# A deeper ring for the gathered rows, and W loaded straight to the place of its low parts, in a recommender's top tower

**Trace summary.** The page is one execution under the profiler, slowest core; times in us unless marked ns, Lnnn a source line. Parts: engine busy times, 40 slices in busy tenths (PEclk is TensorE's granted clock), DMA queues, the critical chain, the costliest instruction groups (busy, mean ns, idle before and its releaser), DMA issues.

```text
span 195.9 us, 2254 instructions
## 1 busy us (share of the span) xinstructions
PE 158.4 (81%) x765; PEld 136.6 (70%) x765; DVE 111.8 (57%) x205; ACT 103.1 (53%) x196; POOL 109.4 (56%) x122
## 2 busy tenths in 40 slices
PE   0038968969788729989995699999993899999895
PEld 0016756958678607889993498999881698899893
DVE  2449999988787922025776710426748604358721
ACT  2638995954998802035984603236893405345401
POOL 5777777773777887650677774731777750011200
PEclk9999999987999996999999589999999699999999
DMA  5999999221121112210122221110211120000000
GB/s 124 330 369 369 332 426 317 55 57 40 40 54 48 36 40 57 52 41 1 27 54 57 54 54 31 49 40 3 53 52 49 51 57 0 0 0 0 3 0 0
DMA packets 9444, 16.76 MB, mean 86 GB/s; under 512 B 3605, under 2 KB 4121, under 8 KB 9305
## 3 DMA queue, kind: packets, MB, share of 16 engines
q1 hardware_dynamic: 5976, 9.53, 14.5%
q0 software_dynamic: 3456, 7.08, 13.5%
HBM read 16.61 MB, written 0.00 MB: 85 GB/s over the span
## 4 chain that ended last, share of the span: by engine, by line
PE 51%; POOL 14%; DMA 12%; ACT 8%; DVE 7%; issue 7%; ACTq 0%
POOL rows L241 14%; DMA rows<-in_tbl,ids_sb 12%; PE h_ps L567 9%; PE h_ps L568 8%; PE h_ps L569 8%; PE gram_ps L596 6%; PE tp_ps L546 4%; PE h_ps L611 2%; PE h_ps L613 2%; PE h_ps L612 2%; DVE stage_a L424 2%; ACT stage_a L301 2%; DVE y L416 2%; PE gram_ps L670 2%; ACT y L291 2%
## 5 line engine op out<-in xcount | busy, mean ns | idle before, releaser
L241 POOL DMA_INDIRECT rows<-in_tbl,ids_sb x108 | 105.5, 977 | 52.9 <-issue 27.7
L567 PE MATMUL h_ps<-w_hi,e 128*128 128x512 f32 x108 | 54.3, 503 | 0.3 <-DVE e L404 0.3
L404 DVE TENSOR_TENSOR e<-tp_ps,e 128x512 fp32r<-128x512 f32 (+1 forms) x28 | 31.6, 1138 | 37.3 <-ACT e L273 37.0
L546 PE MATMUL tp_ps<-ident,rows 128*128 128x128 f32 x108 | 25.3, 307 | 30.7 <-DMA rows<-in_tbl,ids_sb 26.8
L568 PE MATMUL h_ps<-w_lo,e 128*128 128x512 f32 x108 | 45.4, 420 | 0.0
L273 ACT ACTIVATE e<-tp_ps 128x512 fp32r<-128x512 f32 (+1 forms) x28 | 28.9, 1055 | 31.4 <-PE tp_ps L546 31.3
L569 PE MATMUL h_ps<-w_hi,e 128*128 128x512 f32 x108 | 45.0, 417 | 0.0
L546 PEld LDWEIGHTS tp_ps<-ident,rows 128*128 128x128 f32 x108 | 14.2, 146 | 40.1 <-DMA rows<-in_tbl,ids_sb 23.1
L567 PEld LDWEIGHTS h_ps<-w_hi,e 128*128 128x128 f32 x108 | 33.3, 308 | 2.7 <-DVE e L404 0.6
L568 PEld LDWEIGHTS h_ps<-w_lo,e 128*128 128x128 f32 x108 | 34.0, 315 | 0.7
L569 PEld LDWEIGHTS h_ps<-w_hi,e 128*128 128x128 f32 x108 | 33.2, 307 | 1.0
(11 more groups left out here) (67 smaller groups left out, 133.2 us busy)
## 6 DMA issues: line engine op xcount, KB each, us to landing
stage_a<-in_W_top SPq DMA_DIRECT2D x10, 512.0 KB, 6.2
w_pairs<-in_W_pairs SPq DMA_DIRECT2D x1, 1792.0 KB, 9.2
rows<-in_tbl,ids_sb POOLq DMA_INDIRECT x108, 2.5
y<-in_W_top SPq DMA_DIRECT2D x3, 512.0 KB, 11.1
w<-in_W_top SPq DMA_DIRECT2D x1, 512.0 KB
y<-in_W_top SPq DMA_DIRECT2D x1, 256.0 KB, 4.3
out_y<-stage_a SPq DMA_DIRECT2D x4, 0.5 KB
ids_sb<-in_ids SPq DMA_DIRECT2D x1, 40.5 KB, 3.7
```

Of the source, the lines that this page charges most:

```text
L241: nc.gpsimd.indirect_dma_start(rows[:, n % RING, :], None, tables[f], bass.IndirectOffsetOnAxis(ids_sb[:, t, f:f + 1], 0)).then_inc(rows_l ...
L404: nc.vector.tensor_tensor(features(1, fs[0], fs[-1] + 1), tp_ps[k % 2][:, 0:len(fs), :], features(0, fs[0], fs[-1] + 1), ALU.subtract).the ...
L546: nc.tensor.transpose(tp_ps[k % 2][:, i, :], rows[:, n % RING, :], ident[:, :]).then_inc(transposed, 1)
L567: nc.tensor.matmul(out, hi, w_hi[:, f, :], start=f == 0, stop=False)
```

**Timings so far.**

| what | value |
|---|---|
| median of three runs | 199.52 us (197.75 to 200.28) |
| the profiled execution: its own time | 197.75 us |
| its span in the trace | 195.9 us |
| mean granted clock of TensorE in it (1 is full) | 0.956 |
| PE busy | 158.4 us (81%) |
| VectorE busy | 111.8 us (57%) |
| GpSimd busy | 109.4 us (56%) |
| ScalarE busy | 103.1 us (53%) |
| gathers on GpSimd (L241), 108 | 105.5 us busy, 977 ns each |
| idle time of PE before transposes (L546) | 30.7 us, of which 26.8 us waiting for gathered rows |
| DMA busy, first seven of 40 slices | 5, 9, 9, 9, 9, 9, 9 tenths; 1 or 2 tenths in most after that |

**Computes.**

```python
e = jnp.stack([tbl_0[ids[:, 0]], ..., tbl_26[ids[:, 26]]], axis=1)      # 512 x 27 x 128
interactions = jnp.einsum('bfd,bgd->bfg', e, e)
flat_interactions = interactions[:, TRIU_I, TRIU_J]                     # 351 pairs
z = jnp.concatenate([e.reshape(B, -1), flat_interactions], axis=1)
h = jnp.concatenate([z, dense_ctx], axis=1)                             # 512 x 3823
h = jnp.maximum(h @ W_top1 + b_top1, 0.0)                               # 512 x 512
h = jnp.maximum(h @ W_top2 + b_top2, 0.0)                               # 512 x 256
y = h @ W_top3
```

**Modification.** The ring has 14 places in place of 8. In the first tile GpSimd may be 8 rows ahead of PE's transposes, as before; in the later tiles 12. The W chunks are loaded to the place of `w_lo` (as `w_raw`), all 14 DMAs are issued without a wait, and `w_lo` is written over them. The staging tile goes; `x_full`, `h1T`, `h2T` and `y_row`, which lay in it, get places of their own. The PSUM copies of W go round 5 banks in place of 4, the fifth being `h1_ps[1]`. `x_full` is zeroed at the start in place of between the first gram sums. The DMA of `w_pairs` is issued after the small loads.

```diff
-    RING = 8
+    RING = 14
+    LEAD0, LEAD = 8, 12
-    STAGE_A, STAGE_Y = 10, 6
-    STAGE = STAGE_A + STAGE_Y
+    W_BANKS = 5
...
         w_lo = sb("w_lo", [P, F, H1], f32r)
+        w_raw = sb("w_raw", [P, F, H1], f32, at=home["w_lo"])
...
         def w_ps(c):
-            if c == F - 2:
-                return h1_ps[1][:, :]
             if c == F - 1:
                 return tp_ps[(NQ - 2) % 2][:, :, :].rearrange("p q b -> p (q b)")
-            return gram_ps[:, 512 * (c % 4):512 * (c % 4) + H1]
+            if c % W_BANKS == W_BANKS - 1 or c == F - 2:
+                return h1_ps[1][:, :]
+            return gram_ps[:, 512 * (c % W_BANKS):512 * (c % W_BANKS) + H1]
...
+        def w_ps_free(c):
+            return c if c == F - 2 else c - W_BANKS + 1
...  # SyncE
-                if c >= STAGE:
-                    sp.wait_ge(w_lo_ready, c + n - STAGE)
-                sp.dma_start(stage(c, n),
+                sp.dma_start(w_raw[:, c:c + n, :],
                              W_top1[c * D:(c + n) * D, :].rearrange("(c p) n -> p c n", p=P)).then_inc(w_sem(c), 16)
-            sp.dma_start(w_pairs[:, :, :], W_pairs).then_inc(pairs_loaded, 16)
             sp.dma_start(w2[:, :, :], W_top2.rearrange("(c p) n -> p c n", p=P)).then_inc(small_loaded, 16)
...
+            sp.dma_start(w_pairs[:, :, :], W_pairs).then_inc(pairs_loaded, 16)
...  # GpSimd
-                    if n >= RING:
-                        old_t, old_f = divmod(n - RING, F)
+                    lead = LEAD if t else LEAD0
+                    if n >= lead:
+                        old_t, old_f = divmod(n - lead, F)
                         pool.wait_ge(transposed, old_t * (F + 1) + old_f + 1)
...  # ScalarE and VectorE, split_w
-                    elif c >= 4:
-                        act.wait_ge(w_lo_ready, c - 3)
-                    last = nc.scalar.activation(w_ps(c), stage(c)[:, 0, :], ACT.Copy)
+                    elif c >= W_BANKS:
+                        act.wait_ge(w_lo_ready, w_ps_free(c))
+                    last = nc.scalar.activation(w_ps(c), w_raw[:, c, :], ACT.Copy)
...  # ScalarE, half_a
-                if part == 0 and t == 0:
-                    act.wait_ge(w_lo_ready, F - 2)
...  # VectorE
             nc.vector.memset(e[:, :, :, F:ROWS].bitcast(f32), 0.0).then_inc(pads_ready, 1)
+            nc.vector.memset(x_full[:, :, :], 0.0).then_inc(x_zeroed, 1)
...
-                if t == 1:
-                    nc.vector.memset(x_full, 0.0).then_inc(x_zeroed, 1)
...  # PE, gram
-                        pe.wait_ge(w_lo_ready, F - 2)
+                        pe.wait_ge(w_lo_ready, F - 3)
```

More of the change, by code:

```diff
@@ L35, in dlrm_tower @@
     assert B == NT * P and D == P and CTX < ROWS and H1 == 512 and H2 == 256 and F == 4 * CI - 1 and F <= ROWS
-    assert STAGE_Y * H1 <= NG * GM
     def quad_features(q):
@@ L43, in dlrm_tower @@
         sizes = [("w_hi", F * H1), ("w_lo", F * H1), ("e", 2 * P * ROWS), ("wp", 2 * CI * H1), ("x", 2 * CI * P),
-                 ("y", NG * GM), ("stage_a", STAGE_A * H1), ("w2", HC * H2), ("rows", RING * D), ("ident", P),
+                 ("y", NG * GM), ("x_full", CI * P), ("h1T", H1), ("h2T", MC * P), ("y_row", P), ("w2", HC * H2), ("rows", RING * D), ("ident", P),
                  ("ids_sb", NT * F), ("ctx_sb", NT * CTX), ("b2", 8), ("w3", 8)]
@@ L74, in dlrm_tower @@
         h1 = y[:, 0:H1]
[L75 to L83, removed]
+        x_full = sb("x_full", [P, CI, P], f32)
+        h1T = sb("h1T", [P, HC, P], f32)
+        h2T = sb("h2T", [P, MC, P], f32)
+        y_row = sb("y_row", [1, P], f32)[:, :]
         w2 = sb("w2", [P, HC, H2], f32)
@@ L126, in dlrm_tower @@
         rows_landed = [sem(f"rows_landed{i}") for i in range(RING)]
-        w_landed = [sem(f"w_landed{i}") for i in range(STAGE // PER_DMA)]
+        w_landed = [sem(f"w_landed{i}") for i in range(-(-F // PER_DMA))]
         pairs_loaded = sem("pairs_loaded")
@@ L167, in ctx_ps @@
             return tp_ps[(t * NQ + NQ - 1) % 2][0:CTX, QF - 1, :]
-        def stage(c, n=1):
-            s = c % STAGE
-            return stage_s[:, s:s + n, :] if s < STAGE_A else stage_y[:, s - STAGE_A:s - STAGE_A + n, :]
         def w_sem(c):
-            return w_landed[c % STAGE // PER_DMA]
-        def w_count(c):
-            return 16 * (c // STAGE + 1)
+            return w_landed[c // PER_DMA]
+        def w_ps_free(c):
+            return c if c == F - 2 else c - W_BANKS + 1
         def gram_view(part, b):
@@ L254, in split_w @@
             def split_w(c):
-                act.wait_ge(w_sem(c), w_count(c))
-                last = nc.scalar.activation(w_hi[:, c, :], stage(c)[:, 0, :], ACT.Copy)
+                act.wait_ge(w_sem(c), 16)
+                last = nc.scalar.activation(w_hi[:, c, :], w_raw[:, c, :], ACT.Copy)
                 if c % 2 == 0:
@@ L390, in split_w @@
                 if c % 2 == 1:
[L391 to L394, removed]
+                    dve.wait_ge(w_sem(c), 16)
+                    if c >= W_BANKS:
+                        dve.wait_ge(w_lo_ready, w_ps_free(c))
+                    nc.vector.tensor_copy(w_ps(c), w_raw[:, c, :]).then_inc(w_copied, 1)
                     dve.wait_ge(w_copied, c // 2 + 1)
```

**Effect.** Run time went down by 7.3%.

The changed kernel takes 184.0 us (median of 12 runs, 181.89 to 190.52) against 199.08 us before (median of 12, 195.34 to 201.03). Both kernels have two groups of times (before: near 194 and near 199.5 us; after: near 183.5 and near 188.5 us), and the ratio of 0.927 (95% interval 0.921 to 0.934), which counts only the runs within 1.5% of each kernel's fastest, sets the lower group of after against five runs of before of which four, at 197.75 to 198.2 us, are of its upper group.

What follows compares the result with a forecast made beforehand. PE was taken to bound the kernel, standing still for rows GpSimd gathers too late. Waits of 8.1 us plus 0.81 us zeroing, less 2 us coming back, took 199.5 to 192.6 us; forecast 192.5 us, range 189 to 197 us.

Steps and rivals of the forecast that it cites:

- the ring of 8 fills: At the gram matmuls PE transposes nothing; GpSimd stands 3.15 us at 49 us, 6.94 us at 94 us; PE waits later.
- four more gathers inside the stop: Third and fourth tiles: four more rows of lead give 5 us, so PE's waits of 2.3 and 2.7 us both go.
- the second tile's stop: Second tile: GpSimd's whole stop of 3.15 us goes, and about that much of PE's 5.9 us of waiting for rows.
- 2 us would come back: Transposes that no longer wait for rows run into waits for VectorE's low parts and the moves of the pairs: 2 us.
- The net of 6.9 us: Whole kernel: the saving forecast, 8.9 us of gains less 2 us that come back, taken from 199.5 us.
- the clock, which was left out of the sum: Shorter stops may also keep PE's clock up; named as possible, not counted, no size given.
- The zeroing of x_full: Between the first gram sums: the zeroing leaves the chain, saving 0.81 us.
- W is loaded at once to its place: First tile: no gain expected, since DMA engines are already full through its W loads, hardly held up by the staging.
- 8.1 us of waits: Second to fourth tiles: PE's waits for rows removed, 3.15 us in the second plus 2.3 and 2.7 us.

**Why the prediction was wrong: the direction and the mechanism held, two terms of the sum were missing.**

**The main cause.** The changed kernel is faster because GpSimd may gather 12 rows ahead of PE's transposes in the later tiles. That lead alone, put into the kernel before, gave 184.8 us, and the whole change with the lead put back to 8 gave 199.1 us, where the kernel before is. With VectorE's subtractions on w_pairs spread out, which takes a disturbance of the gathers out of both, the changed kernel took 194.3 us with a lead of 8 and 183.4 us with one of 12: 10.9 us, or about 10 us once the two chips are set against the kernel before beside them.

**What was right.** The prediction said that the ring of 8 fills while PE is at the gram matmuls, that GpSimd's stops there (3.15, 6.94 and 7.10 us in the trace before) turn into waits for rows later in the tile, and that four more gathers inside the stop remove 2.3 and 2.7 us of waiting in the third and fourth tiles. In the trace after, both waits are gone. The price of the second tile's stop held too: with the lead of 8 and the subtractions spread, PE's wait for rows there is 2.9 us, near the 3.15 us of the stop. It also said that 2 us would come back as waits for VectorE's low parts. They came back as 0.8 us in each of the two tiles (1.4 to 2.2 and 1.5 to 2.3 us), so 1.6 us. In the pair of traces with the subtractions spread, whose kernels differ by the lead alone, PE's waits for rows after the first tile fall from 9.6 to 1.0 us, those for the low parts after the first tile rise from 2.2 to 5.3 us, and PE's idle time falls by 5.5 us. The net of 6.9 us that was forecast is near that.

**What failed first: the clock, which was left out of the sum.** The prediction said of PE's clock only that it was not counted. In the traces that were compared it is about half of what the lead gives. With the lead of 12 in place of 8 the same 765 matmuls kept PE busy for 152.6 in place of 158.7 us, 6.1 us less, beside the 5.5 us less of idle time. In the third tile, after five waits of 0.49 to 1.38 us within 6 us, PE's matmuls started 0.43 us apart for 5.7 us, the lower level of its clock (1.2 GHz), where they start 0.24 us apart otherwise (2.4 GHz); with one wait of 2.2 us in their place, this lasted 2.6 us. The granted clock from 130 to 153 us was 0.86 with the lead of 8 and 1.00 with 12. The rows for this term were in the profile before: a granted clock of 0.956 over 195.9 us is 17 us at half speed (twice 0.044 times 195.9), worth up to 8.6 us, and three of the four falls in the clock row come where PE had waited for rows in the second to fourth tiles (near 75, 110 and 155 us):

```profile
PEclk9999999987999996999999589999999699999999
```

The 6.1 us are a figure of one pair of executions. A fall near 45 us, in the first tile, shows up in some executions and not in others; in this pair only the one with the lead of 8 has it, and it makes 1.0 us of the 6.1 us, but the first tile's fifth gram part begins only 0.5 us later for it (52.38 against 51.89 us). Two of the four executions with the lead of 8 had a granted clock of 0.973 in place of 0.956 and were 1.4 to 1.6 us shorter. By the same working they spent about 10 us at half speed, where the lead of 12 spent 3 us, so an estimate of the clock's part in them is 3.5 us. The term left out was worth some 3.5 to 6 us.

The Trainium skill, on the page "TensorE: Matmul & The Clock Gate", section "Part 1: The HAM clock gate", describes this as a gate that PE's activity holds open, with half rate as the state that it falls back to; the two distances between matmuls measured here, 0.43 and 0.24 us, agree with two levels (their ratio is 1.8, where that of the levels is 2).

**What failed second: the second tile.** Its 5.9 us of waiting were cut by the stop of 3.15 us and the rest was left standing, without asking what the rest was. The prediction had GpSimd start a gather every 1.25 us and lose ground in one place of each tile; in the second tile it loses ground in two. The rest was one gather of 4.1 us among gathers of 0.95 us. VectorE splits the seven chunks of w_pairs there in one go of 4.3 us, with both inputs in SBUF. In the traces before and after alike, the gather that begins about 1 us into it is held, and ends 0.82 to 0.83 us after it. With the subtractions spread, PE waited 2.9 us for rows in place of 5.9 us in the kernel before. With the seven subtractions spread over the tile, the kernel before took 194.3 us (four runs, 193.7 to 195.2), and the changed kernel 183.4 us (four runs, 182.6 to 183.6); left as they were, the two kernels took either about the same as that or some 5 us more. So the seven in a row are what makes the two groups. In five traces with the seven in a row, four have a gather of 4 us or more and the fifth has none; the four executions with it took 188.3 to 190.5 us (changed) and 197.8 us (before, and with the lead put back), the one without it 183.8 us (the kernel before with the lead alone). No quick execution of the kernel before or of the changed one as it stands was traced, so that its gather ran free is inferred from these.

That explains the rest of the difference of medians, 15.1 us where the lead gives 10.9 us. Of the 26 runs of the kernel before, 7 lie below 196 us and 19 above; of the 15 of the changed kernel, 7 lie below 185 us and 8 above 187 us. The median before is one of a held gather, and the median of 184.0 us after is, by its time, one without. Lower group against lower group (183.5 against 194 us) and upper against upper (188.6 against 199.5 us) both give 10 to 11 us, and in each kernel the held gather costs about 5 us. Whether the change makes the long gather rarer or the 12 runs fell well is open: in three further runs of the changed kernel on another occasion all three were in the upper group. So these 4 us of the measured gain may be luck. Without them the changed kernel would have taken 188.2 to 189.1 us by an estimate (199.1 less 10.9 or 10 us), which is at the lower end of the forecast range.

The Trainium skill, on the page "SBUF — State Buffer", section "Who interferes with whom", says that a VectorE instruction with two SBUF inputs contends with a GpSimd instruction that reads SBUF, and calls what they share an exclusive lock for which the order of issue decides who waits. The traces agree in kind: a gather reads its row numbers from ids_sb, a tile in SBUF, and the one behind the seven took 4.1 us. They do not show that every such gather waits: some that began within the subtractions took the usual 0.94 us. The same section infers that such subtractions leave the descriptor work of GpSimd's DMAs alone; for gathers the measured 4.1 us decides otherwise.

**What gave nothing.** The zeroing of x_full, 0.81 us in the chain of before, was counted as a gain. With all of the change but the lead, the span was 196.0 us against 195.9 us. The zeroing went, and the first tile's later gram part still began at 52.05 in place of 52.15 us, because another wait for VectorE, 1.25 us before and 1.24 us after, stood behind it. That W is loaded at once to its place gave nothing that can be seen either, as forecast: with the subtractions spread and the lead of 8, the changed kernel took 194.31 us and the kernel before 194.3 us.

**The sum as measured.** Idle time 5.5 us and clock 6.1 us for the lead in the traced pair (11.6 us between the two, 10 to 10.9 us between medians), about 4 us because the median after has no held gather, nothing for W and the zeroing. Forecast were 6.9 us: 8.1 us of waits and 0.8 us for the zeroing, less 2 us that come back.

**What to carry to other kernels.**

A ring is too short when the consumer has a stretch in which it takes nothing from it and waits for the producer afterwards. Compare the producer's pace with those waits: here 2.3 to 3 us of waiting per tile at a pace of 1.25 us a gather, and four more places removed it, although the stops of 6.94 and 7.10 us did not go whole (4.09 and 5.79 us were left). Whether fewer places would do was not measured. When waits of PE are taken away, price them twice, as idle time and as matmuls at the half clock after them; the second can be as large as the first (some 3.5 to 6 us here, beside 5.5 us of idle time), and the profile before shows it as the mean granted clock below one. Look at the single longest instance of each repeated instruction: one gather of 4.1 us among a hundred of 0.95 us was worth 3 us of idle time and about 5 us of the kernel's time, and explained two groups of times.

**What the runs showed of the hardware that was not expected.**

- A gather that GpSimd issues can be held by a row of VectorE subtractions with two SBUF inputs, and then ends 0.81 to 0.83 us after their end, whether there are seven (4.3 us, gathers of 4.1 and 4.95 us), three (1.9 us, a gather of 2.62 us) or two (1.3 us, one of 1.55 us). Not every one is. In one trace a gather got through within the seven in 1.46 us, and two behind it in 0.94 us. It began 0.64 us after their start, and the held ones 0.18 us or 1.0 us after it. In the two traces with the subtractions spread and a lead of 8, the gathers beside the three took 0.94 to 0.98 us, and one that began 0.38 us into a row of two took 1.09 or 1.13 us and ended 0.2 us after it. What decides is open.
- Five short waits (4.3 us in all, the longest 1.38 us) cost PE's clock more than one of 2.2 us: 5.7 us against 2.6 us at the half clock after them. One of 2.26 us in the fourth tile of the same trace was followed by one matmul 0.42 us before the next, and then by the full rate, so the length of a wait alone does not settle it.
- The two groups of times of one kernel on one core, 5 us apart, went away in all four runs of each kernel when seven VectorE instructions were moved. How the gathers fall against those seven changes from one execution to the next: the gather beside them began 0.18, 0.64 or about 1.0 us after their start.
